# Four mixed layers on eight cores: the last layer's experts placed inside its attention block, and 4-bit units moved between engines

## The chip, the cores and the metric

One Trainium2 chip, all eight cores, no communication between them. Two cores share a batch element: both compute three layers for it in full, and the last layer's outputs for half of the positions each (two tiles of 128). The metric is the device time in microseconds of the slowest core; lower is better.

## The reference

Input x is 4 x 512 x 256. Each of four layers computes

```python
xn = layernorm(x); s = attn_i(xn); g = silu(ffn_i(xn)); x = x + s * g
```

with a different pair each time:

- Layer 0: a selective scan (Mamba, 16 states, inner width 256) and 8 experts of width 128, two per token.
- Layer 1: a gated delta rule (16 value heads of 128, a causal convolution of width 4 on q, k and v) and an MLP of width 2048 whose weights are packed 4-bit codes with a scale for each 32 values.
- Layer 2: linear attention with 16 heads, and 16 experts of width 176 with two shared ones.
- Layer 3: latent attention (16 heads, causal) and two experts of width 512, one with gelu, one with relu; a token takes the one whose score is higher.

A 4-bit code has three magnitude bits m and a sign; the magnitudes are 0, 0.5, 1, 1.5, 2, 3, 4, 6. Twice the magnitude is m + relu(m - 4) + relu(2m - 12).

## The kernel before, in words

All is float32 with features on partitions, or tokens on partitions, 128 at a time. Every layer is one or more blocks: in a block each engine runs a list of its own, in order, with semaphores between the lists; blocks are parted by a barrier of all engines (`end_of_iteration`, L40, which also clears the semaphores). The order of each list is written out by hand.

**4-bit units.** The packed weights of layer 1 come in four turns of six units (gate, up, down, low and high codes), each 128x512 values. VectorE extracts magnitude and sign bits (`take_unit`, L227, two steps), ScalarE makes relu(m - 4), relu(2m - 12) and the sign (`unpack_unit`, L238, three activations), GpSimd copies, adds twice, scales the sign and multiplies (`finish_unit`, L249, one cast and four two-input steps). Buffers exist twice, so a unit waits for the unit two before it. `EARLY_UNITS` = 4 (L267) units of turn 0 are unpacked in layer 0, the other two beside layer 1's first inverse; units of later turns beside the second inverse of the turn before. SP loads codes with `load_codes` (L216), which waits for the units whose buffer it fills.

**Layer 0** (`mamba_and_experts`, L270). Before the scan loop VectorE's list is: norm, take units 0 and 1, `small(0)` (a softplus step L575 and `log1p_small`, L71, of four steps), maxima, `small(1)`, `routing` (L551), take unit 2, `join(0)` (`log1p_join`, L78, five steps, then two more), `hidden(0)`, take unit 3, `join(1)`; then 32 scans (L632) with products and expert sums between. GpSimd's list is: finish unit 0, two subtractions for the rows of B and C (L515, L518), finish units 1 to 3, then the 32 products (L530) that the scans consume. ScalarE unpacks units 0 and 1 after it has kept the turned rows, 2 and 3 between rows and silu. TensorE runs the experts of the layer beside the scans.

**Layer 1's start** (`delta_rule_and_mlp`, L946). TensorE: gate rows, projections of four q/k tiles (L1130), running sums (L1118), their transposition, decay rows (L1148). VectorE: norm, the `same` tables, a wait for two small loads, then gates, conv(0) (L1772, three steps of shifted multiply-add from a bank), rates, sums, rows of sums (which signal `crow`), decay of the start, conv(1) to conv(3). ScalarE: gates, taps 0 and 1, decay of the start, taps 2 and 3, decays (L1495 to L1501), then silu and square per tile (L1469, L1476). GpSimd's first work is the triangles (L1653), after the first `build_l`.

**Layer 3** (`latent_attention`, L2154, then `two_experts`, L2528). Attention runs 32 units (16 heads, 2 tiles): scores, maxima (VectorE), exponentials (ScalarE), normalised (VectorE), turned by TensorE (L2251), copied by ScalarE, attended (L2264). After the loop TensorE turns units 30 and 31, attends head 14, projects tile 0 with all but the last head pair (`out`, L2271), attends head 15, and projects the rest; ScalarE copies the two result banks to `s_own` (L2428). Barrier. Then a block that only waits for the weights (issued at the start of the attention block), barrier, and the experts' block: 8 up products (L2561; four matmuls of 128x256 each) through three banks with the scores after the first, ScalarE's gelu and relu (L2580), two down products (L2570; 16 matmuls each), VectorE's bias, mask and sum (L2594 to L2602), ScalarE's silu (L186), `update_of_row` (L189: both tiles times `s_own`, then both added). Barrier. SP stores both tiles with one DMA (L2665).

## Time and profile before

| | us |
|---|---|
| median of 3 runs | 988.03 (987.17 to 1024.98) |
| the profiled execution, its own time | 985.2 |
| its span, core 0, the slowest (others 970.5 to 982.7) | 983.5 |
| busy in the span: TensorE / VectorE / ScalarE / GpSimd | 804.6 / 649.0 / 487.6 / 299.1 |
| mean granted TensorE clock, core 0 | 0.932 of full |

Busy time counts computing instructions, so an engine that waits for a semaphore is idle. "[idle before <-releaser]" in a timeline names what ended the idle time ahead of an instruction.

### The profile page before, as it was taken

How to read it: one execution, taken by the hardware profiler on the slowest of the kernel's cores; microseconds unless marked ns; L12 is line 12 of the kernel's file. 1: busy time of each engine (PE TensorE's matmuls, PEld its weight loads, DVE VectorE, ACT ScalarE, POOL GpSimd, SP SyncE). 2: the span in 40 equal slices, each digit the busy share in tenths (PEclk: the TensorE clock that was granted, in tenths of full speed). 3: DMA queues.
4: the chain of work that ended last, by engine and by line, in shares of the span. 5: the costliest groups of instructions: out<-in, count | busy, mean ns of one | idle time of the engine just before them, and what ended most of it. 6: DMA issues, size and time to landing. Idle time of an engine off the chain costs nothing. (4 is left out here: it accounts for less than half of the span.)

```text
span 983.5 us, 12601 instructions; the slowest of 8 cores (970.5 to 983.5 us)
## 1 busy us (share of the span) xinstructions
PE 804.6 (82%) x4083; PEld 600.0 (61%) x4083; DVE 649.0 (66%) x1421; ACT 487.6 (50%) x974; POOL 299.1 (30%) x364
## 2 busy tenths in 40 slices
PE   4559976489888798987898887998776899799986
PEld 2224433257876667865577755797554688667765
DVE  4999986587755686645977558764333666668831
ACT  4466622855655655558465565633321433345532
POOL 3684520059760463820548504600020000000000
PEclk9779996699999999999999999999877999899998
DMA  7000003003000003000020030000077700200000
GB/s 193 11 0 1 1 0 114 1 0 108 23 1 22 0 1 110 22 1 23 0 109 22 1 95 0 2 1 1 1 234 263 235 1 1 97 1 1 1 1 11
DMA packets 17297, 42.00 MB, mean 43 GB/s; under 512 B 7376, under 2 KB 8688, under 8 KB 15184
## 3 DMA queue, kind: packets, MB, share of 16 engines
q1 hardware_dynamic: 15568, 30.86, 9.9%
q0 software_dynamic: 1664, 10.34, 3.0%
q8 instruction: 33, 0.54, 0.2%
q14 instruction: 32, 0.26, 0.1%
HBM read 36.67 MB, written 0.26 MB: 38 GB/s over the span
## 5 line engine op out<-in xcount | busy, mean ns | idle before, releaser
L1772 DVE SCALAR_TENSOR_TENSOR dr_qkv<-bank,dr_cw,dr_qkv 128x511 f32<-128x511 f32 (+2 forms) x96 | 71.3, 747 | 9.2 <-ACT dr_qkv L1464 6.9
L1653 POOL TENSOR_SCALAR_AFFINE_SELECT dr_L<-dr_L 128x512 f32<-128x512 f32 x16 | 10.2, 636 | 220.7 <-DVE dr_L L1790 220.7
L1194 PE MATMUL bank<-dr_W,dr_X 128*128 128x128 f32 x384 | 52.7, 280 | 24.4 <-DVE dr_W L1820 24.4
L1194 PEld LDWEIGHTS bank<-dr_W,dr_X 128*128 128x128 f32 x384 | 48.0, 191 | 37.5 <-DVE dr_W L1820 33.8
L1526 ACT ACTIVATE dr_X<-bank 128x256 f32<-128x256 f32 x96 | 35.5, 382 | 71.1 <-PE bank L1180 71.1
L1130 PE MATMUL bank<-xn_fm,dr_wq 128*128 128x512 f32 x128 | 63.1, 621 | 3.7 <-DVE dr_A L1803 3.7
L1680 POOL COPY dr_Lc<-dr_L 128x256 f32<-128x256 f32 x96 | 53.4, 612 | 8.6 <-PE bank L1184 8.6
L765 PE MATMUL bank<-e_part,e_w 128*128 128x512 f32 (+1 forms) x200 | 53.8, 414 | 0.8 <-DVE shared L931 0.8
L530 POOL TENSOR_TENSOR ma_dbx<-ma_u,ma_b_row 128x512 f32<-128x512 f32 x32 | 43.6, 1371 | 34.7 <-DVE ma_h L632 34.7
L342 PE MATMUL bank<-ma_hc,ident 128*128 128x512 f32 x64 | 37.0, 665 | 13.0 <-DVE ma_hc L595 13.0
L632 DVE TENSOR_TENSOR_SCAN ma_h<-ma_da,ma_dbx 128x512 f32<-128x512 f32 x32 | 45.7, 1430 | 2.3 <-POOL ma_dbx L530 1.3
L1332 PE MATMUL bank<-dr_wo,dr_o 128*128 128x256 f32 x128 | 33.6, 408 | 16.5 <-DVE dr_o L1915 16.5
L765 PEld LDWEIGHTS bank<-e_part,e_w 128*128 128x128 f32 (+1 forms) x200 | 38.2, 200 | 8.9 <-DVE shared L931 1.2
L1820 DVE TENSOR_TENSOR dr_W<-bank,dr_same 128x256 f32<-128x256 f32 x96 | 37.8, 415 | 8.4 <-PE bank L1184 7.5
L1332 PEld LDWEIGHTS bank<-dr_wo,dr_o 128*128 128x128 f32 x128 | 24.7, 201 | 25.1 <-DVE dr_o L1915 20.7
L1130 PEld LDWEIGHTS bank<-xn_fm,dr_wq 128*128 128x128 f32 x128 | 23.5, 198 | 24.9 <-issue 19.7
L838 ACT ACTIVATE e_hp<-shared 128x512 fp32r<-128x512 f32 (+1 forms) x25 | 15.8, 632 | 45.5 <-DVE shared L931 45.5
L2335 POOL MEMSET mla_wv<- 128x512 f32 x1 | 0.5, 526 | 119.1 <-POOLq L49 119.1
L1833 DVE TENSOR_TENSOR dr_Yb<-dr_Ya,bank 128x256 f32<-128x256 f32 x48 | 20.2, 422 | 22.3 <-PE bank L1194 21.7
L1156 PE MATMUL bank<-dr_qkv 128*128 128x128 f32 x128 | 22.8, 344 | 14.6 <-DVE dr_qkv L1963 14.6
L1464 ACT ACTIVATE dr_qkv<-bank,dr_cw 128x512 f32<-128x512 f32 x32 | 22.0, 689 | 25.3 <-PE bank L1130 24.8
L1234 PE MATMUL bank<-xn_fm,nv_wgt 128*128 128x256 f32 x128 | 33.0, 380 | 0.0
(386 smaller groups left out, 2282.6 us busy)
## 6 DMA issues: line engine op xcount, KB each, us to landing
e_w<-in_e_w POOLq DMA_DIRECT2D x4, 1328.0 KB, 14.2
dr_wq<-in_dr_wq SPq DMA_DIRECT2D x4, 1024.0 KB, 6.5
e_w<-in_e_w POOLq DMA_DIRECT2D x1, 2560.0 KB, 23.9
e_w<-in_e_w SPq DMA_DIRECT2D x1, 2048.0 KB, 13.2
dr_wg<-in_dr_wg SPq DMA_DIRECT2D x4, 512.0 KB, 7.6
dr_wo<-in_dr_wo SPq DMA_DIRECT2D x4, 512.0 KB, 4.0
mla_wo<-in_mla_wo SPq DMA_DIRECT2D x1, 2048.0 KB, 9.9
mla_wqn<-in_mla_wqn SPq DMA_DIRECT2D x1, 1536.0 KB, 9.5
```

The source lines that it names most:

```text
L342: pe.matmul(y_ps[k][:], ident[:], hc[:, i % 4, :], start=(n == 0), stop=(n == NS - 1)).then_inc(sig["y_used"], 1)
L530: pool.tensor_tensor(dbx[:, i % 4, :], u[:, k, :], b_row[:, n % 3, :], ALU.mult).then_inc(sig["dbx"], 1)
L632: dve.tensor_tensor_scan(h[:, i % 2, :], da[:, i % DA, :], dbx[:, i % 4, :], 0.0, ALU.mult, ALU.add).then_inc(sig["h"], 1)
L765: last = pe.matmul(out, l, r, start=(q == 0), stop=(q == len(terms) - 1))
L1130: last = pe.matmul(ps[TILE[i]][:], wq[:, k, i * P:(i + 1) * P], xn_fm[:, k, :], start=(k == 0), stop=(k == K2 - 1))
L1194: last = pe.matmul(ps[WB[j]][:, HW + q * P:HW + (q + 1) * P], X[:, j, q, :], W[:, j, of_pair(q)], start=True, stop=True)
L1234: last = pe.matmul(ps[MLP][:, n * HS:(n + 1) * HS], w_[:, gi % 2, k, f * P:(f + 1) * P], xn_fm[:, k, z_ * HS:(z_ + 1) * HS], start=(k == 0 ...
L1332: last = pe.matmul(out_cols, o[:, c % 2, h, :], wo[:, h, :], start=(h == 0), stop=(h == HG - 1))
L1526: act.activation(X[:, j].rearrange("p q n -> p (q n)"), ps[XB[j]][:, 0:HW], ACT.Copy).then_inc(sig["xt"], 1)
L1680: pool.tensor_copy(Lc[:, j, s - 1, :].rearrange("p (h n b) -> p h n b", h=HG, n=1 << s), L[:, c].rearrange("p h (b two n) -> p h two n b", ...
L1772: ins = dve.scalar_tensor_tensor(out=qkv[:, i, n:], in0=ps[TILE[i]][:, 0:S - n], scalar=cw[:, i, 3 - n:4 - n], in1=qkv[:, i, n:], op0=ALU. ...
L1820: dve.tensor_tensor(blocks(W[:, j]), blocks(ps[WB[j]][:, 0:HW]), bc(same[s - 1][:], 2, 1 << s), ALU.mult).then_inc(sig["w"], 1)
```

## The change

It has three parts.

1. Layer 3: the experts' block is gone. Its up products, scores and down products are put into TensorE's list after the attention's loop, between the last two turns and the last two attends, relu expert first; out() of both tiles comes last, with all head pairs at once. The up products go through banks 4, 0, 2 and 3. ScalarE's activations and VectorE's sums follow in the same block. Each tile of x is updated from the bank with the attention's result (no `s_own`), and stored by itself as soon as it is there.
2. Layer 0: `EARLY_UNITS` is 2, not 4. Units 0 and 1 are made by ScalarE (m/2 and a quarter-scaled sign, two copies) and VectorE (four two-input steps), none by GpSimd.
3. Layer 1: units 2 and 3 are taken by VectorE ahead of the gates, unpacked by ScalarE after the gates and after tap(2), finished by GpSimd as the first thing, behind a wait for `crow`. conv(0) and the wait for two small loads stand after the decay of the start.

```diff
 def finish_unit(pool, v, turn, u):
-    nv, n, nib, r_ = v["sig"], turn * NV_UNITS + u, u % 2, u % 2
+    n, nib, r_ = turn * NV_UNITS + u, u % 2, u % 2
+    nv, m = v["sig"], n - EARLY_UNITS
...
-    pool.wait_ge(nv["mag"], n + 1)
+    pool.wait_ge(nv["mag"], m + 1)
...
+def halve_unit(act, v, u):
+    nv = v["sig"]
+    act.wait_ge(nv["sgn"], u + 1)
+    act.activation(v["hi4"][:, u, :], v["m"][:, u, :], ACT.Copy, scale=0.5)
+    act.activation(v["sgn"][:, u, :], v["sg"][:, u, :], ACT.Copy, scale=-0.25, bias=1.0).then_inc(nv["part"], 1)
+
+def whole_unit(dve, v, u, st):
+    nv, to = v["sig"], v["wgt"][:, 0, u, :]
+    half, sgn = v["hi4"][:, u, :], v["sgn"][:, u, :]
+    dve.wait_ge(nv["part"], u + 1)
+    st.mark(dve.tensor_tensor(sgn, sgn, v["scale"][:, 0, :], ALU.mult))
+    st.link(dve.scalar_tensor_tensor(out=to, in0=half, scalar=2.0, in1=half, op0=ALU.max, op1=ALU.add))
+    st.link(dve.scalar_tensor_tensor(out=to, in0=to, scalar=6.0, in1=to, op0=ALU.max, op1=ALU.add))
+    dve.scalar_tensor_tensor(out=to, in0=to, scalar=8.0, in1=sgn, op0=ALU.subtract, op1=ALU.mult).then_inc(nv["done"], 1)
+
-EARLY_UNITS = 4
+EARLY_UNITS = 2
...
@@ layer 0, ScalarE
                 keep_turned(act, g)
-                unpack_unit(act, packed, 0, 0)
-                unpack_unit(act, packed, 0, 1)
+                for unit in range(EARLY_UNITS):
+                    halve_unit(act, packed, unit)
...
-                unpack_unit(act, packed, 0, 2)
                 row_of_b(0)
                 silu(0)
                 row_of_b(1)
-                unpack_unit(act, packed, 0, 3)
@@ layer 0, GpSimd
-                finish_unit(pool, packed, 0, 0)
-                pool.wait_ge(packed["sig"]["done"], 1)
...
-                pool.wait_ge(sig["rest2"], 1)
-                for unit in range(1, EARLY_UNITS):
-                    finish_unit(pool, packed, 0, unit)
@@ layer 0, VectorE
-                take_unit(dve, packed, 0, 0)
-                take_unit(dve, packed, 0, 1)
+                for unit in range(EARLY_UNITS):
+                    take_unit(dve, packed, 0, unit)
+                for unit in range(EARLY_UNITS):
+                    whole_unit(dve, packed, unit, eo)
...
                 routing()
-                take_unit(dve, packed, 0, 2)
                 join(0)
                 hidden(0)
-                take_unit(dve, packed, 0, 3)
                 join(1)
@@ layer 1, ScalarE
                         gates_and_rates()
+                        unpack_unit(act, packed, 0, EARLY_UNITS)
...
                         tap(2)
+                        unpack_unit(act, packed, 0, EARLY_UNITS + 1)
                         tap(3)
@@ layer 1, GpSimd
+                pool.wait_ge(pre["crow"], 1)
+                for u in range(EARLY_UNITS, NEXT):
+                    finish_unit(pool, packed, 0, u)
@@ layer 1, VectorE
-                dve.wait_ge(pre["part"], 16 * len(steady))
+                for u in range(EARLY_UNITS, NEXT):
+                    take_unit(dve, packed, 0, u)
...
                         gates()
-                        dve.wait_ge(sig["cw_in"], 16)
-                        conv(0)
                         rates()
                         running_sums()
                         rows_of_sums()
                         decay_of_start()
-                        for i in range(1, QK):
+                        dve.wait_ge(sig["cw_in"], 16)
+                        dve.wait_ge(pre["part"], 16 * len(steady))
+                        for i in range(QK):
                             conv(i)
@@ layer 3, SP
+                for t in range(CHQ):
+                    sp.wait_ge(te["new"], t + 1)
+                    sp.dma_start(d["out"][:, t, :], x_own[:, t, :]).then_inc(store, 16)
@@ layer 3, TensorE
+                pe.wait_ge(te_sem["weights"], 16 * len(te_pairs))
+                pe.wait_ge(sig["e"], NU - 2)
+                expert_up(0)
+                expert_up(1)
                 turn(NU - 2)
+                expert_up(2)
                 turn(NU - 1)
+                expert_up(3)
                 attend(NH - 2)
-                most = range(NP - 1)
-                pe.wait_ge(sig["ot"], NP - 1)
-                out(0, most)
+                expert_up(4)
+                expert_up(5)
                 attend(NH - 1)
-                out(1, most)
+                expert_up(6)
+                expert_up(7)
+                expert_scores()
+                expert_down(0, 1)
+                expert_down(1, 0)
+                pe.wait_ge(sig["pt"], NU - 1)
                 pe.wait_ge(sig["ot"], NP)
                 for t in range(CHQ):
-                    out(t, [NP - 1])
+                    out(t, range(NP))
@@ layer 3, ScalarE
+                attended(NP - 2)
+                act.wait_ge(te_sem["weights"], 16 * len(te_pairs))
+                expert_hidden(0)
+                expert_hidden(1)
                 turned(NU - 2)
+                expert_hidden(2)
                 turned(NU - 1)
-                attended(NP - 2)
+                expert_hidden(3)
+                expert_hidden(4)
+                expert_hidden(5)
                 attended(NP - 1)
-                for t in range(CHQ):
-                    act.wait_ge(sig["y_ps"], t + 1)
-                    act.activation(s_own[:, t, :], y_bank[t][:, 0:D], ACT.Copy)
+                expert_hidden(6)
+                expert_hidden(7)
+                gates_of_row(act, te, gate, lambda t: acc[:, t, :], lambda t: act.wait_ge(te["acc"], t + 1))
@@ layer 3, VectorE, after normalise(NU - 1): scores, masks, biases and sums as in two_experts, then
+                for t in range(CHQ):
+                    dve.wait_ge(te["up_silu"], t + 1)
+                    dve.wait_ge(sig["y_ps"], t + 1)
+                    dve.tensor_tensor(gate[:, t, :], gate[:, t, :], y_bank[t][:, 0:D], ALU.mult).then_inc(te["gs"], 1)
+                    dve.wait_ge(te["gs"], t + 1)
+                    dve.wait_ge(g["own_sig"]["picked"], CHQ * SHARERS)
+                    dve.tensor_tensor(x_own[:, t, :], x_own[:, t, :], gate[:, t, :], ALU.add).then_inc(te["new"], 1)
@@ the program
-                        sp.dma_start(d["out"], g["x_own"][:]).then_inc(main["store"], 16)
-                        sp.wait_ge(main["store"], 16)
+                        sp.wait_ge(main["store"], 16 * CHQ)
```

The new TensorE helpers, cut to what orders them:

```python
def expert_up(u):
    e, f = ORDER[u]                    # (1, 0..3), then (0, 0..3)
    if u >= 4:
        pe.wait_ge(te["h"], u - 3)
...
def expert_down(n, e):
    pe.wait_ge(te["h"], FT * (n + 1))
    if n == 0:
        pe.wait_ge(sig["ot"], NP - 1)
```

## Rows read from the trace of the kernel before

**Rows 1.** Busy time in stretches: stretch, length, PE, PEld, DVE, ACT, POOL, clock, DMA.
```profile
36.10:56.00 19.90, 7.69 (x15) 2.84 (x15) 19.31 (x18) 13.54 (x18) 15.37 (x11) 0.78 0.00 0
57.00:79.80 22.80, 17.43 (x43) 8.50 (x43) 21.34 (x25) 12.27 (x17) 15.70 (x11) 0.76 0.00 1
79.80:142.00 62.20, 56.19 (x154) 26.75 (x152) 56.43 (x76) 34.51 (x46) 26.19 (x21) 0.97 0.00 0
...
958.00:984.00 26.00, 16.63 (x72) 14.16 (x72) 4.90 (x15) 7.44 (x13) 0.00 (x0) 0.84 0.03 11
```

**Rows 2.** Timeline of the first layer, VectorE: start, length, instruction [idle before, releaser].
```profile
20.62 0.86 DVE L575 TENSOR_SCALAR ma_wz<-ma_az 128x512 f32<-128x512 f32 x1 [7.26 <-ACT ma_az L453]
...
27.14 0.41 DVE L575 TENSOR_SCALAR ma_wz<-ma_az 128x512 f32<-128x512 f32 x1
...
28.99 4.04 DVE L75 SCALAR_TENSOR_TENSOR ma_dt<-ma_dt,ma_az 128x512 f32<-128x512 f32 x3
...
35.63 0.42 DVE L234 TENSOR_SCALAR nv_m<-nv_code 128x512 int32<-128x512 int32 x1
...
36.30 0.68 DVE L80 SCALAR_TENSOR_TENSOR ma_wz<-ma_wz,ma_az 128x512 f32<-128x512 f32 x1
...
40.43 1.64 DVE L84 TENSOR_TENSOR ma_dt<-ma_dt,ma_wz 128x512 f32<-128x512 f32 x1
...
57.08 2.17 DVE L632 TENSOR_TENSOR_SCAN ma_h<-ma_da,ma_dbx 128x512 f32<-128x512 f32 x1 [1.25 <-POOL ma_dbx L530]
```

**Rows 3.** The same timeline: ScalarE, GpSimd and TensorE in the first layer.
```profile
15.18 0.62 ACT L246 ACTIVATE shared<-nv_sg 128x512 f32<-128x512 int32 x1
...
17.31 1.26 POOL L259 TENSOR_TENSOR nv_wgt<-nv_wgt,shared 128x512 f32<-128x512 f32 x1
...
21.28 1.21 POOL L515 TENSOR_TENSOR ma_rest<-ma_xp,ma_rows 32x512 f32<-32x512 f32 x1
...
27.02 3.60 PE L368 MATMUL bank<-xn_fm,e_w 128*128 128x512 f32 x4 [3.51 <-DMA e_w<-in_e_w]
```

**Rows 4.** Timeline of the second layer's start: ScalarE, VectorE, GpSimd.
```profile
175.07 1.14 ACT L1495 ACTIVATE dr_A<-bank,dr_ncum 128x128 f32<-128x128 f32 x4 [1.72 <-PE bank L1148]
175.10 6.76 DVE L1772 SCALAR_TENSOR_TENSOR dr_qkv<-bank,dr_cw,dr_qkv 128x511 f32<-128x511 f32 x9
...
184.69 0.61 ACT L1469 ACTIVATE dr_qkv<-dr_qkv 128x512 f32<-128x512 f32 x1
...
194.09 0.64 POOL L1653 TENSOR_SCALAR_AFFINE_SELECT dr_L<-dr_L 128x512 f32<-128x512 f32 x1 [60.56 <-DVE dr_L L1790]
```

**Rows 5.** One line's instructions over the span: the conv steps, min/median/max ns.
```profile
L1772 DVE SCALAR_TENSOR_TENSOR dr_qkv<-bank,dr_cw,dr_qkv x96: 739/748/750, 166.6 to 632.9; 128x511 f32<-128x511 f32 x32, 128x510 f32<-128x510 f32 x32, 128x509 f32<-128x509 f32 x32
```

**Rows 6.** Groups by line, 945 to 984 us, TensorE: count, busy us, mean ns, idle.
```profile
L2271 PE MATMUL bank<-mla_wvo,mla_oT 128*128 128x256 f32 x32 | 7.2, 379 | 0.0
...
L2570 PE MATMUL bank<-te_wb,te_h 128*128 128x256 f32 x32 | 7.1, 379 | 0.0
...
L2264 PE MATMUL bank<-mla_PT,mla_kvz 128*128 128x256 f32 (+1 forms) x16 | 2.9, 327 | 0.0
...
L2251 PE MATMUL bank<-ident,mla_pr 128*128 128x128 f32 x10 | 1.7, 284 | 1.6 <-DVE mla_pr L2460 1.6
...
L2551 PE MATMUL bank<-te_wg,own_fm 128*128 128x2 f32 x8 | 0.9, 241 | 0.0
```

**Rows 7.** Timeline of the last layer's end.
```profile
944.98 0.60 PE L2251 MATMUL bank<-ident,mla_pr 128*128 128x128 f32 x4
...
953.79 4.05 PE L2271 MATMUL bank<-mla_wvo,mla_oT 128*128 128x256 f32 x18
...
969.49 7.07 PE L2570 MATMUL bank<-te_wb,te_h 128*128 128x256 f32 x32
...
979.70 0.76 DVE L196 TENSOR_TENSOR x_own<-x_own,te_gate 128x256 f32<-128x256 f32 x2
981.07 0.35 SPq L2665 DMA_DIRECT2D out<-x_own  x1
```

More of the change, by code:

```diff
@@ L1689, in _ @@
                     if gi == 0:
-                        for u in range(EARLY_UNITS, NU):
+                        for u in range(NEXT, NU):
                             finish_unit(pool, packed, 0, u)
@@ L2151, in latent_weights, with last_layer @@
     return (first, pairs), (second, pairs2), w
-def latent_attention(nc, g, d, weights, last):
+def last_layer(nc, g, d, weights, last, store):
     NH, DN, DR, DV, QL, KL = 16, 128, 64, 128, 192, 64
@@ L2188, in latent_attention @@
         turn_bank = lambda u: ps[(1, 5)[u % 2]]
-        y_bank = [ps[0], ps[2]]
+        te = signals(nc, ctx, "te", "lg lc m m1 up h down y z acc up_silu gs new")
+        te_sem, te_pairs, te_wg, te_wa, te_wb, te_ba, te_bb = last
+        FT = 2 * D // P
+        te_h, te_lc, te_m = sb("te_h", [P, 2, FT, SQ]), sb("te_lc", [P, CHQ, 2]), sb("te_m", [P, 2, CHQ])
+        te_y, acc, gate = sb("te_y", [P, 2, CHQ, D]), sb("te_acc", [P, CHQ, D]), sb("te_gate", [P, CHQ, D])
+        x_own = g["x_own"]
+        UP = lambda u: ps[(4, 0, 2, 3)[u % 4]][:, 0:SQ]
+        LG, DOWN, y_bank = ps[5], {1: ps[6], 0: ps[4]}, [ps[0], ps[1]]
+        ORDER = [(1, f) for f in range(FT)] + [(0, f) for f in range(FT)]
         LAG = 4
@@ new lines, in _ @@
+                dve.wait_ge(te["down"], 1)
+                for t in range(CHQ):
+                    dve.tensor_tensor(te_y[:, 1, t, :], DOWN[1][:, t * D:(t + 1) * D], te_bb[:, 1, :], ALU.add).then_inc(te["y"], 1)
+                dve.wait_ge(te["m1"], 1)
+                for t in range(CHQ):
+                    dve.wait_ge(te["y"], t + 1)
+                    dve.tensor_scalar(te_y[:, 1, t, :], te_y[:, 1, t, :], te_m[:, 1, t:t + 1], None, ALU.mult).then_inc(te["z"], 1)
+                dve.wait_ge(te["down"], 2)
```

135 lines of the change are left out of this document (49 added, 86 removed).

## Prediction

> **What bounds the kernel now.** I read the busy time of each engine in stretches first, then the timeline of the three stages that the change touches, for the last one also its groups by line. The layers stand one behind another with barriers between, so a microsecond taken out of the chain of one stage comes off the end. No engine bounds the whole; each stage is read for itself.
>
> *First layer, its start.* From 36.1 to 56.0 us VectorE is busy for 19.31 of 19.9 us, TensorE for 7.69 [rows 1]: VectorE's list is the chain. But its instructions are longer than they need be. A step with two inputs in SBUF, 128x512, takes 0.68 us (L80) or 1.64 us (L84); the four-step `log1p_small` of tile 1 with its softplus step needs 27.14 to 33.03 [rows 2]. The long ones lie where GpSimd works on the 4-bit units, with steps of 1.26 us and more that have two inputs too [rows 3]. So three units on GpSimd, four such steps each, cost VectorE 0.95 us per step. When VectorE is through, the first scan still waits 1.25 us for GpSimd's product, and starts at 57.08. Before 20.62, VectorE was idle for 7.26 us [rows 2]: free room.
>
> *Second layer, its start.* The decays of the first tiles start on ScalarE at 175.07, after 1.72 us of idle; VectorE runs nine conv steps in 6.76 us from 175.10; ScalarE wants the last of these tiles at 184.69; GpSimd first works at 194.09, idle for 60 us before [rows 4].
>
> *Last layer, its end.* TensorE turns, attends and projects until 957.84, then there is a barrier; the experts' up products come, partly at the 1.2 GHz level (mean granted 0.84 from 958 to 984 [rows 1]), the down products until 976.56, six small VectorE steps until 980.46, a barrier, and the store, issued at 981.07 [rows 7]. The chain is TensorE up to 976.56, then VectorE.
>
> **The change part by part.**
>
> *(a) First layer: units 0 and 1 on VectorE, units 2 and 3 gone from it.* VectorE gets four two-input steps per unit, eight in all; at 0.68 and 0.03 of gap that is 5.7 us. This form (the same tile twice, a fused maximum) is not in the trace; it is bounded by 0.68 and 1.64 [rows 2]. I take 0.68, since GpSimd stands still beside it but for one subtraction of 1.21 us [rows 3]. They start when ScalarE has halved unit 0, which costs it two copies, not three activations. Its third activation for unit 0 stood at 15.18 [rows 3], so the unit is ready at 15.2, and VectorE ends at 15.2 + 5.7 + 0.9 (that subtraction in the way) = 21.8. Of these 6.6 us 5.4 lie in the idle before 20.62; 1.2 do not.
>
> From 21.8 on: `small(0)` is 2 steps with one input of 0.41 (L575, 27.14 [rows 2]) and 3 of 0.68, with gaps 3.05; maxima 0.6; GpSimd's second subtraction in the way 0.7; `small(1)` 3.05; the routing 2.6 as before (33.03 to 35.63); `join(0)` 7 two-input steps, 5.04; the hidden product 0.6; `join(1)` 5.04, with one product of GpSimd for the first scan, which is now possible early, in the way, 0.95. That makes 21.6, so the first scan starts at 43.4 and not at 57.08 [rows 2]: **13.7 us** earlier. The four `take` steps (0.33 apart, from 35.63) are gone from it, and the wait of 1.25.
>
> What else could be late there: TensorE begins expert 0 at 27.02, released by its weights' DMA, for 3.60 us [rows 3]; the up product and a spread follow, then ScalarE's row copy, a table load and silu(0), some 8 us behind the gate: 35.0. VectorE wants it at 36.8: 1.8 us of slack. Bounds of (a): 10 (silu late by 2, locks twice as dear) and 15 (no lock in the way).
>
> The 32 scans behind it keep their pace: VectorE is busy for 56.43 of 62.2 us there [rows 1].
>
> *(b) Second layer: units 2 and 3.* VectorE's four take steps come before the gates, where it waits for data: nothing. ScalarE gets twice three activations: the first three between gates and the first tap, where it waits for TensorE; the next three (0.6 apart, 1.9 us) before tap(3) and the decays, covered by the idle of 1.72 at 175.07 [rows 4]: **0.2 us** late; 1.9 if that cover is gone. SP's wait for two units done, ahead of its code loads, is met earlier than before. GpSimd starts on its units when the rows of sums are there, about 174.6, for 2 x 5 steps of 1.26, to 187.2, and is free before 194.09; behind it queue only the triangles. conv(0) goes behind the sums, so VectorE has four tiles to convolve from 175.1, at 2.25 each 9.0 us, to 184.1; ScalarE wants the last one at 184.9. The conv steps read a bank and took 739 to 750 ns in all 96 cases, beside GpSimd or not [rows 5]. Cost 0, at worst 1.5. The move of conv(0) by itself gains nothing: TensorE comes to the sums only after all projections. Bounds of (b): 0 and 3.5 later.
>
> The Trainium skill, "Perfetto Trace Analysis", section Optimizing Scalar/DVE Operations, says that where VectorE is saturated, moving work off it to ScalarE or "even GPSIMD" may make sense, but that the port which GpSimd and VectorE share may undo this. By its first half alone (a) would be 5.7 us slower than before; 1.64 beside 0.68 says that the second half decides here. "SBUF — State Buffer", section SBUF: two separate sides, calls the port an exclusive lock, the loser blocked for the whole instruction: then each GpSimd step left in the way costs 1.26 and not 0.95, and the gain would be about 1 us less.
>
> *(c) Last layer.* TensorE's work now runs on from 945.6, the end of the turn of unit 29 (944.98 and 0.60 [rows 7]). Its sum: the up products, 32 of the form and count of the down products, 7.1 at full clock; scores 0.9; two turns 1.1 (1.7 less the 0.6 of unit 29); two attends 2.9; down 7.1; out 7.2 [rows 6]: 26.3, to 971.9 instead of 976.56. ScalarE follows one product behind; it loads the table for Gelu while TensorE attends, and its last hidden tile is ready near 957, the down product that needs it starts near 961. The turn of unit 30 is issued 0.9 us later, behind two up products; only ScalarE waits for it, and the attend that needs its copy comes 5 us later. Sums, masks and silu of both tiles end near 967, before out(1): hidden. On the path stay one product and one addition of 0.38 each (0.76 for two [rows 7]) with signals, 0.9: 972.8. That piece was 3.9 us before, 976.56 to 980.46. The last tile's store is issued then, not 0.6 us later behind a barrier; the barriers that are left run beside the transfer. From issue to end it was 983.5 - 981.07 = 2.4, so the end is at 975.2: **8.3 us** earlier, 4.7 + 3.0 + 0.6. Bounds: 5 (barriers outlast the transfer, stalls of 2.5 between up products) and 9.5.
>
> Sum: 13.7 - 0.2 + 8.3 = 21.8. The profiled execution of 985.2 (span 983.5) would be 963.4. The median of the runs is 988.03, 2.8 more, an ordinary spread of 0.3%; I put the forecast on it: 966.2.
>
> **The rivals.**
>
> *R1, another chain holds the first layer.* For: the slack is only 1.8 us, and a DMA's landing, two table loads and products at the low clock stand in it. Against: ScalarE loses six activations and VectorE's delays reach it less. Price: 3 to 5 of the 13.7 us; 970.
>
> *R2, the last layer gives little.* Up products push turns and attends, ScalarE works in a new order with a table load in it, and out() of both tiles, 7.2 us, stands at the very end, where before most of it filled the wait for the last turned tile. Against: a sum of 26.3 has room for all that, and each wait listed is met. Price: 4 us; 970.
>
> *R3, slower: the clock.* In the scans' loop the granted clock is 0.76 of full in the first 22.8 us and 0.97 then; at 0.97 TensorE is busy for 56.19 of 62.2 us [rows 1], so at the 1.2 GHz level it could not keep up: a group of four scans, 10.6 us, would take some 8 us more. The level rose after some time in the loop. If it stays low for three groups longer, the gain is gone; with four the time is 966.2 + 33 = 999. Against: TensorE has the same products ahead of the loop as before, only closer together.
>
> *R4, more.* For that same reason the low level may end earlier: 3 us more, 963 to 961.
>
> **How the numbers follow.** Forecast 0.62, R1 0.17, R2 0.13, R3 0.04, R4 0.04. The forecast's own range is 963 to 969. The whole goes from 961 (R4) to 973 (R1 and R2 at full price); R3 is left out. 2% of 988.03, about what a measurement of this kernel can tell from no change, is at 968.3. Below it lie 0.87 of the forecast, a quarter of R1 and R2, all of R4: 0.54 + 0.07 + 0.04, so 0.65 faster, 0.31 within, 0.04 slower.
>
> **What would show it.** Right: the first scan starts at 42.5 to 44.5, and of the joins' fourteen steps one or two are over 0.7; in the second layer the decays follow an idle near 0 and GpSimd is through before its first triangle; in the last TensorE has no hole over 0.5 us between turn(29) and out(1), at a granted clock of 1.00, and the last store is issued 1 us after TensorE's end. Wrong: a first scan after 47 with VectorE waiting in the joins; conv steps over 0.75; a hole in the last 26 us; a clock under 0.9 in the loop after its first 23 us.

## The result, and the profile after

The changed kernel took **962.94 us**, the median of four runs, beside 987.6 for the kernel before on the same chip; the ratio is 0.975, its 95% interval 0.9715 to 0.9785. The forecast was 966.2 (961 to 973). The profiled execution took 961.69 (span 960.0, core 2, the slowest), and its forecast was 963.4, so 23.5 us were won where 21.8 were expected. Some executions of either kernel fall into a slower state, in which cores of one die run at a lower granted clock; ratios and intervals here leave them out.

The slowest core is another one now (0 before, 2 after). From the one to the other the first scan came 12.7 us earlier, the loop behind it took 1.1 less, the stretch from there to turn(29) 0.1 more, and the end 9.9 less: 23.5. The stretch of some 790 us between layer 0's end and turn(29), most of which the change does not touch, differs by over 10 us from core to core in either kernel (786.7 to 797.2 before, 786.6 to 797.2 after), so a stage is read on all eight cores, from its own start. Mean over the cores, in brackets lowest and highest, all read from the timelines:

| us | before | after |
|---|---|---|
| start of the first scan | 57.4 (56.3-58.3) | 43.4 (42.4-44.4) |
| from there to layer 0's sum into `x_res` | 90.1 (89.4-91.0) | 90.1 (89.7-91.4) |
| from there to layer 1's first triangle | 45.3 (43.5-46.5) | 45.2 (43.2-46.5) |
| from turn(29) to the end of the span | 37.5 (36.81-38.53) | 28.6 (28.60-28.62) |

Layer 0 gave 14.0 us and kept them, layer 1's start gave nothing back, and the last layer gave 8.9 in the mean (9.9 from core 0 before to core 2 after).

The first scan depends on more than the work ahead of it: ScalarE keeps the turned input (L154) only after layer 0's loads have landed, and that was at 13.2 us in the mean before and at 13.7 after. The rows, first core 0 before, then core 2 after:

```profile
13.01 1.06 ACT L154 ACTIVATE xn_fm<-bank 128x512 f32<-128x512 f32 x2
...
14.41 1.07 ACT L154 ACTIVATE xn_fm<-bank 128x512 f32<-128x512 f32 x2
```

Counted from there, the first scan starts after 44.3 us (44.06 to 44.59) before and after 29.8 (29.65 to 29.98) in the changed kernel: the work itself became 14.5 us shorter, and 0.5 of it was lost to a later input. This count repeats (29.8 again in the changed kernel's second profile and in the run with layers 0 and 1 alone), so the experiments on layer 0 below use it.

All rows of the changed kernel below are of core 2. First the busy time in stretches that answer to [rows 1]: VectorE's joins ahead of the first scan, the first part of the loop, its rest, the last layer.

```profile
33.10:44.30 11.20, 5.83 (x16) 2.33 (x15) 10.79 (x16) 8.65 (x10) 1.27 (x1) 1.00 0.00 0
44.40:67.20 22.80, 17.59 (x43) 8.62 (x44) 20.98 (x27) 14.25 (x21) 15.84 (x11) 0.78 0.01 1
67.20:134.00 66.80, 58.11 (x165) 27.07 (x163) 61.48 (x82) 34.97 (x47) 26.00 (x21) 1.00 0.00 0
931.90:956.90 25.00, 24.95 (x127) 21.82 (x125) 5.58 (x18) 9.71 (x19) 0.00 (x0) 1.00 0.02 6
```

VectorE is as busy in the joins as before (10.79 of 11.2 us), but needs 0.67 us for one of its 16 instructions and not 1.07 for one of 18: it did not get more room, its instructions became short. GpSimd's 15.37 us beside them are 1.27. On this core the loop starts with nearly the same piece at the low clock as on core 0 before (0.78 beside 0.76 over 22.8 us); six of the other cores have 0.85 there, where before all eight lay between 0.76 and 0.82. In the last row TensorE is busy for 24.95 of 25.0 us, at a granted clock of 1.00.

The timeline of VectorE in the first layer, as [rows 2]:

```profile
16.54 0.69 DVE L282 TENSOR_TENSOR shared<-shared 128x512 f32<-128x512 f32 x1 [2.44 <-ACT shared L273]
...
20.53 1.52 DVE L284 SCALAR_TENSOR_TENSOR nv_wgt<-nv_wgt 128x512 f32<-128x512 f32 x1
...
23.01 0.43 DVE L591 TENSOR_SCALAR ma_wz<-ma_az 128x512 f32<-128x512 f32 x1 [0.23 <-ACT ma_az L474]
...
23.93 2.97 DVE L75 SCALAR_TENSOR_TENSOR ma_dt<-ma_dt,ma_az 128x512 f32<-128x512 f32 x3
...
33.11 0.68 DVE L80 SCALAR_TENSOR_TENSOR ma_wz<-ma_wz,ma_az 128x512 f32<-128x512 f32 x1
...
36.01 0.69 DVE L84 TENSOR_TENSOR ma_dt<-ma_dt,ma_wz 128x512 f32<-128x512 f32 x1
...
38.67 1.45 DVE L80 SCALAR_TENSOR_TENSOR ma_wz<-ma_wz,ma_az 128x512 f32<-128x512 f32 x1
...
44.39 1.22 DVE L646 TENSOR_TENSOR_SCAN ma_h<-ma_da,ma_dbx 128x512 f32<-128x512 f32 x1
```

Step L84, 1.64 before, takes 0.69. Three places are still stretched, and each stands beside one of GpSimd's three steps that are left (20.20 and 23.70, the subtractions, and 38.30, the first product). ScalarE, GpSimd and TensorE beside it, as [rows 3]:

```profile
35.00 0.60 ACT L494 ACTIVATE e_sg<-bank 128x512 f32<-128x512 f32 x1
...
20.20 1.30 POOL L532 TENSOR_TENSOR ma_rest<-ma_xp,ma_rows 32x512 f32<-32x512 f32 x1 [19.68 <-ACT ma_rows L467]
...
38.30 1.27 POOL L544 TENSOR_TENSOR ma_dbx<-ma_u,ma_b_row 128x512 f32<-128x512 f32 x1 [13.39 <-DVE ma_u L602]
...
27.76 3.36 PE L389 MATMUL bank<-xn_fm,e_w 128*128 128x512 f32 x4 [0.96 <-DMA e_w<-in_e_w]
```

silu(0) (L494) ends at 35.60; VectorE takes its result at 38.07. The start of the second layer, as [rows 4]:

```profile
161.62 1.14 ACT L1511 ACTIVATE dr_A<-bank,dr_ncum 128x128 f32<-128x128 f32 x4
...
161.94 8.99 DVE L1794 SCALAR_TENSOR_TENSOR dr_qkv<-bank,dr_cw,dr_qkv 128x511 f32<-128x511 f32 x12
...
171.24 0.61 ACT L1485 ACTIVATE dr_qkv<-dr_qkv 128x512 f32<-128x512 f32 x1
...
161.19 0.63 POOL L255 CAST nv_wup<-nv_m 128x512 f32<-128x512 int32 x1 [40.08 <-DVE dr_crow L1777]
...
171.80 1.27 POOL L265 TENSOR_TENSOR nv_wup<-nv_wup,shared 128x512 f32<-128x512 f32 x1
...
180.65 0.64 POOL L1674 TENSOR_SCALAR_AFFINE_SELECT dr_L<-dr_L 128x512 f32<-128x512 f32 x1 [7.58 <-DVE dr_L L1812]
```

The decays start with no idle time ahead of them, GpSimd is through at 173.07 and waits 7.58 us for its first triangle, and twelve conv steps beside it take 749 ns each. The end, as [rows 7]:

```profile
931.36 0.60 PE L2313 MATMUL bank<-ident,mla_pr 128*128 128x128 f32 x4
931.79 1.89 PE L2240 MATMUL bank<-own_fm,te_wa 128*128 128x256 f32 x8
...
942.79 7.15 PE L2258 MATMUL bank<-te_wb,mla_te_h 128*128 128x256 f32 x32
949.78 7.07 PE L2333 MATMUL bank<-mla_wvo,mla_oT 128*128 128x256 f32 x32
...
956.96 0.42 DVE L2620 TENSOR_TENSOR mla_te_gate<-mla_te_gate,bank 128x256 f32<-128x256 f32 x1 [2.57 <-PE bank L2333]
957.41 0.43 DVE L2623 TENSOR_TENSOR x_own<-x_own,mla_te_gate 128x256 f32<-128x256 f32 x1
...
954.41 3.79 SPq L2230 DMA_DIRECT2D out<-x_own  x2
```

From 931.96 to 956.85 TensorE has no hole at all; VectorE ends 0.99 later, at 957.84, the second store is issued at 957.87, and the span ends 2.1 us after that.

### The profile page after: what moved, and what is told of

Read it like the earlier page. It is cut to its first block and busy times, and to the rows that moved or that the text cites. A ratio compares the mean times of both kernels' runs of the same rounds, so it can differ in the third digit from the quotient of the medians.

```text
span 960.0 us, 12556 instructions; the slowest of 8 cores (950.4 to 960.0 us)
## 1 busy us (share of the span) xinstructions
PE 800.3 (83%) x4083; PEld 596.3 (62%) x4083; DVE 643.4 (67%) x1429; ACT 485.0 (51%) x970; POOL 282.6 (29%) x354
## 3 DMA queue, kind: packets, MB, share of 16 engines
q1 hardware_dynamic: 15712, 30.86, 10.6%
## 5 line engine op out<-in xcount | busy, mean ns | idle before, releaser
L1674 POOL TENSOR_SCALAR_AFFINE_SELECT dr_L<-dr_L 128x512 f32<-128x512 f32 x16 | 10.2, 636 | 169.0 <-DVE dr_L L1812 169.0
L363 PE MATMUL bank<-ma_hc,ident 128*128 128x512 f32 x64 | 35.9, 645 | 11.3 <-DVE ma_hc L611 11.3
L1348 PEld LDWEIGHTS bank<-dr_wo,dr_o 128*128 128x128 f32 x128 | 24.5, 199 | 25.1 <-DVE dr_o L1937 20.7
L1146 PEld LDWEIGHTS bank<-xn_fm,dr_wq 128*128 128x128 f32 x128 | 23.5, 198 | 24.2 <-issue 19.8
L1172 PE MATMUL bank<-dr_qkv 128*128 128x128 f32 x128 | 22.0, 334 | 14.5 <-DVE dr_qkv L1985 14.5
L1480 ACT ACTIVATE dr_qkv<-bank,dr_cw 128x512 f32<-128x512 f32 x32 | 22.1, 689 | 23.8 <-PE bank L1146 23.3
L940 DVE TENSOR_TENSOR shared<-shared,bank 128x512 f32<-128x512 f32 (+1 forms) x25 | 17.2, 687 | 23.6 <-PE bank L779 21.8
## 6 DMA issues: line engine op xcount, KB each, us to landing
e_w<-in_e_w POOLq DMA_DIRECT2D x4, 1328.0 KB, 16.5
```

The lines of the kernel that those rows point to most:

```text
L363: pe.matmul(y_ps[k][:], ident[:], hc[:, i % 4, :], start=(n == 0), stop=(n == NS - 1)).then_inc(sig["y_used"], 1)
L1146: last = pe.matmul(ps[TILE[i]][:], wq[:, k, i * P:(i + 1) * P], xn_fm[:, k, :], start=(k == 0), stop=(k == K2 - 1))
L1348: last = pe.matmul(out_cols, o[:, c % 2, h, :], wo[:, h, :], start=(h == 0), stop=(h == HG - 1))
L1480: act.activation(qkv[:, i, :], ps[TILE[i]][:], ACT.Copy, scale=cw[:, i, 3:4]).then_inc(sig["tap0"], 1)
```

## The experiments

Twelve runs were made, in three groups, each group on one chip: eleven other kernels, and the changed one again. There the kernel before took some 999 us (medians 1009.99, 999.33 and 998.33 over all executions), not 987.6; times are therefore given as a ratio to the kernel before beside them. The ratios are too uncertain to tell most of these kernels apart, so what is concluded rests on stages. The changed kernel once more, in the last group, had its first scan at 42.6 in the mean, 29.8 after the turned input; 28.6 from turn(29) to the end on every core; and a ratio of 0.976.

**The last layer alone, the first two alone.** The kernel before with part 1 of the change, and with parts 2 and 3.

> Only the last layer is changed; layers 0 and 1 are those of the kernel before. My theory: the parts of the change are independent, since barriers stand between the layers. From the end of turn(29) to the end of the span 37.9 us before; here 28 to 28.5 as in the changed kernel, so 9.5 us less, and the time is 977 to 979. The rival: part of the last layer's gain in the changed kernel came from earlier layers (another phase of the clock, weights that had landed longer ago); then this stage takes over 30 us here and the time is above 981.

> Only layers 0 and 1 are changed; the last layer is that of the kernel before. My theory: the first scan starts at 42.4 to 44.4 as in the changed kernel, the residual of layer 0 is written some 13 us earlier than before (134 and not 147.3 on core 2), the decays of layer 1 are 12 to 14 us earlier, and the time is 973 to 975. The rival: the gain of the first layer is partly lost in the later layers (they run at another clock or wait for transfers), and the time is above 978; the sum of this gain and of the last layer's would then fall short of the 24.7 us of the whole.

Part 1 alone: ratio 0.988 (0.9793 to 0.9967), 28.6 us (28.60 to 28.70) from turn(29) to the end, first scan at 57.3. Parts 2 and 3 alone: ratio 0.986 (0.9716 to 1.0005), first scan at 42.6, first triangle 45.0 after the residual, the last stage 36.8 to 38.5 as before. Each stage has the changed kernel's length where it is changed and the old one where it isn't, which shows that the parts don't depend on one another. The totals agree with that (1.2% and 1.4%, the whole 2.5%) but show little, as the second interval holds no change at all. One thing in the second run was not expected: on four cores (0, 1, 6 and 7) layer 0's loop took 98 to 99 us, not 90. Two windows of its loop, core 0 and then core 2:

```profile
52.00:140.00 88.00, 82.53 (x199) 38.71 (x197) 73.93 (x98) 44.23 (x59) 32.41 (x26) 0.82 0.00 1
...
52.00:133.00 81.00, 71.81 (x199) 33.86 (x197) 73.23 (x98) 43.96 (x59) 32.18 (x26) 0.98 0.00 1
```

At a mean clock of 0.82 TensorE is busy for 82.53 us with the work of 71.81, in a stretch that became 7 us longer, while VectorE has the same 73 to 74 us of work. It showed again on four cores of the run with the up products behind, and on none of the changed kernel's eight, twice. What brought it about is open.

**Units 2 and 3 back in layer 0.** Is it the units that moved to VectorE, or the ones that left?

```diff
 @@ layer 0, ScalarE
+                unpack_unit(act, packed, 0, 2)
                 row_of_b(0)
                 silu(0)
                 row_of_b(1)
+                unpack_unit(act, packed, 0, 3)
 @@ layer 0, GpSimd, behind the subtractions
+                for unit in range(WHOLE_UNITS, EARLY_UNITS):
+                    finish_unit(pool, packed, 0, unit)
 @@ layer 0, VectorE
+                take_unit(dve, packed, 0, 2)
                 join(0)
                 hidden(0)
+                take_unit(dve, packed, 0, 3)
                 join(1)
```

> The changed kernel, but units 2 and 3 are taken, unpacked and finished in layer 0 again (eight two-input steps of GpSimd behind the subtractions), while units 0 and 1 stay on VectorE. My theory: the port that both engines share is what cost layer 0. Steps of the joins and of log1p_small beside GpSimd's take 1.6 us again, not 0.69; eight of them cost VectorE 8 x 0.95 = 7.6, four take steps 1.3, the first scan waits for unit 3 again 1 us: it starts 8 to 10 us later, at 52 to 54, layer 1 is 0 to 1 us faster, the time is 970 to 973. The rival: the gain came from units 0 and 1 filling VectorE's idle time and from GpSimd's early start; then the two units stay beside other work, the first scan starts before 47 and the time is 963 to 966.

The first scan starts at 53.4 (52.9-54.1); counted from the turned input after 40.0, 10.3 later than in the changed kernel; ratio 0.979 (0.9687 to 0.989), too wide to tell the cases apart. VectorE and GpSimd, core 2:

```profile
36.32 1.64 DVE L84 TENSOR_TENSOR ma_dt<-ma_dt,ma_wz 128x512 f32<-128x512 f32 x1
...
52.97 2.17 DVE L654 TENSOR_TENSOR_SCAN ma_h<-ma_da,ma_dbx 128x512 f32<-128x512 f32 x1 [1.25 <-POOL ma_dbx L550]
...
37.37 1.71 POOL L261 TENSOR_TENSOR shared<-shared 128x512 f32<-128x512 f32 x1
...
49.63 1.53 POOL L265 TENSOR_TENSOR nv_wup<-nv_wup,shared 128x512 f32<-128x512 f32 x1
```

Eight of the joins' steps take 1.63 to 1.64 again, two more 0.98 and 1.09, and the wait of 1.25 is back. From the end of the routing to the first scan it is 21.5 us (31.5 to 52.97) where the changed kernel needs 11.3 (33.11 to 44.39): the joins take 4.1 and 3.5 more, four take steps 1.3, the wait 1.25, together 10.2. So 10.3 of the 14.5 us by which layer 0's start became shorter come from the two units that left. The other 4.2 are the difference between this run and the kernel before, which is that VectorE makes units 0 and 1 itself in its idle stretch and GpSimd doesn't.

**Spare work on GpSimd.** The changed kernel, with steps on a spare tile behind GpSimd's subtractions, which nobody waits for and which wait for nobody but themselves.

```diff
+                pool.memset(spare[:, 0, :], 0.0).then_inc(sig["spare0"], 1)
...
+                for j in range(8):
+                    if j >= 2:
+                        pool.wait_ge(sig["spare1"], j - 1)
+                    pool.tensor_tensor(spare[:, 1 + j % 2, :], spare[:, 0, :], spare[:, 0, :], ALU.add).then_inc(sig["spare1"], 1)
 # the second: range(12), pool.tensor_copy(spare[:, 1 + j % 2, :], spare[:, 0, :])
 # the third:  range(20), pool.memset(spare[:, 1 + j % 2, :], 0.0)
```

> The changed kernel, and eight more steps of GpSimd on a spare tile in layer 0, right behind its two subtractions: two inputs in SBUF, 128x512 each, read and written by nobody else. My theory: the port of the two engines is what counts, not what GpSimd computes. A two-input step of VectorE beside such a step takes 1.6 us instead of 0.69; of eight steps from 26 to 38 us some fall beside TensorE-fed or small instructions, so five to eight of VectorE's steps are stretched by 0.95 us, the first scan starts 5 to 7.6 us later than 43.4, at 48 to 51, and the time is 968 to 971. The rival: VectorE's long steps came from waits on the data of GpSimd and ScalarE for the units; then spare steps cost nothing, the first scan starts at 43 to 44, and the time is 963.

> As the run with eight spare two-input steps of GpSimd, but with twelve spare copies of 128x512 (one input in SBUF). If the port is taken for a whole instruction, whatever it reads, each copy (0.74 to 0.95 us in the kernel before) stretches one step of VectorE by at least half of itself, and the first scan starts 4 to 8 us later than 43.4. If only a second input needs the shared port, VectorE's steps stay at 0.69 and the first scan at 43 to 44.

> As the run with eight spare two-input steps of GpSimd, but with twenty spare memsets of 128x512, which read nothing. If the port is shared for reads alone, the first scan starts at 43 to 44. If writes take it too, VectorE's two-input steps beside a memset are stretched by the memset's length and the first scan starts over 3 us later.

Eight two-input steps: first scan at 47.2 (46.3-48.6). Twelve copies: 45.7 (44.5-46.5). Twenty memsets: 49.8 (48.7-50.4). Counted from the turned input these are 34.3, 32.6 and 37.0 us, so 4.6, 2.9 and 7.2 later than in the changed kernel: the memsets cost the most. The totals (ratio 0.977, 0.9718 to 0.9819, for the first; one execution each of the others) can't show this. Of the first two, core 3; first the two-input steps:

```profile
23.67 10.72 POOL L543 TENSOR_TENSOR ma_spare<-ma_spare 128x512 f32<-128x512 f32 x8
...
22.03 3.70 DVE L75 SCALAR_TENSOR_TENSOR ma_dt<-ma_dt,ma_az 128x512 f32<-128x512 f32 x3
...
27.01 1.14 DVE L73 TENSOR_SCALAR ma_dt<-ma_az 128x512 f32<-128x512 f32 x1
28.19 4.30 DVE L75 SCALAR_TENSOR_TENSOR ma_dt<-ma_dt,ma_az 128x512 f32<-128x512 f32 x3
```

then the copies:

```profile
24.27 9.52 POOL L543 COPY ma_spare<-ma_spare 128x512 f32<-128x512 f32 x12
...
28.07 3.00 DVE L75 SCALAR_TENSOR_TENSOR ma_dt<-ma_dt,ma_az 128x512 f32<-128x512 f32 x3
```

Three L75 steps take 2.14 with GpSimd still, 3.00 beside copies of 0.79 each, 4.30 beside two-input steps of 1.34: in the mean a step of VectorE then lasts a little longer than one of GpSimd (1.00 and 1.43). No data pass between the two, so the rival (waits on the units' data) falls. The expected 5 to 7.6 was too much because only five of VectorE's large steps met the spare ones: 0.73 (3.70 against 2.97 in the changed kernel, where one subtraction stands in the way as here), 0.7 (L73) and 2.16 make 3.6. Two steps on a few values (L573, L583) add 0.3 each; the rest of GpSimd's 10.7 us lay beside small instructions that were not stretched. L73 is a step with one input, 0.43 alone: one-input steps are stretched too, and the copies, which have one input themselves, do it as well. So neither case of the run with the copies was right: they stretch VectorE, but by 0.29 a step of L75, less than half a copy. The SBUF page of the Trainium skill ("SBUF — State Buffer", section Who interferes with whom) says that a VectorE instruction with two inputs in SBUF contends with GpSimd instructions that read SBUF; the trace agrees, 1.43 for a step of L75 where it is 0.71 alone.

The memsets, core 2:

```profile
22.54 2.98 DVE L75 SCALAR_TENSOR_TENSOR ma_dt<-ma_dt,ma_az 128x512 f32<-128x512 f32 x3
...
25.97 7.59 DVE L573 TENSOR_SCALAR e_nm<-e_m 128x4 f32<-128x4 f32 x1
26.05 7.78 DVE L599 TENSOR_SCALAR ma_wz<-ma_az 128x512 f32<-128x512 f32 x1
33.86 0.43 DVE L73 TENSOR_SCALAR ma_dt<-ma_az 128x512 f32<-128x512 f32 x1
34.32 2.14 DVE L75 SCALAR_TENSOR_TENSOR ma_dt<-ma_dt,ma_az 128x512 f32<-128x512 f32 x3
```

GpSimd's twenty run from 24.15 to 33.53. Neither case came out as written. The two-input steps are not touched by them (2.98 for three, against 2.97 in the changed kernel), as the Trainium skill says in that section of a GpSimd instruction that only writes. But a one-input step on four values, issued at 25.97, ends only when the last memset has ended, and the next, normally 0.43, with it. The same two rows, 6.7 to 7.8 long, stand on every core. So a series of writes kept a one-input instruction waiting for the whole series, whereas beside a series of two-input steps such instructions got in (L573, 0.17 in the changed kernel, took 0.46 there and L599 0.41, core 3). Why the one and not the other is not settled: no run varied the gap between the memsets.

**The order and the store in the last layer.**

```diff
 @@ layer 3, TensorE: ScalarE's list in the same order
-                expert_up(0)
-                expert_up(1)
                 turn(NU - 2)
-                expert_up(2)
                 turn(NU - 1)
-                expert_up(3)
                 attend(NH - 2)
-                expert_up(4)
-                expert_up(5)
                 attend(NH - 1)
-                expert_up(6)
-                expert_up(7)
+                for u in range(8):
+                    expert_up(u)
 @@ the other run: layer 3, SP, and the block behind it
-                for t in range(CHQ):
-                    sp.wait_ge(te["new"], t + 1)
-                    sp.dma_start(d["out"][:, t, :], x_own[:, t, :]).then_inc(store, 16)
...
+                        sp.dma_start(d["out"], g["x_own"][:]).then_inc(main["store"], 16)
+                        sp.wait_ge(main["store"], 16)
```

> The changed kernel, but in the last layer the eight up products stand behind both attends instead of between turns and attends; ScalarE's list follows that order. My theory: the up products fill TensorE's wait for the last turned tiles (the maxima, exponentials, sums and copies of the last two units). Without them TensorE stands still for 3 to 5 us between turn(29) and attend(15), so this stage takes 31 to 33 us and not 28; the time is 3 to 5 us longer, 966 to 968. The rival: the gain of the last layer is that of the barriers and of the block that is gone, and the order inside is worth under 1 us: 963 to 964, with no hole over 0.5 us in TensorE.

> The changed kernel, but both tiles are stored by one DMA behind the last block's barrier, as in the kernel before. My theory: the store by tile is worth 0.6 to 1 us: from VectorE's last step to the end of the span 2.16 us in the changed kernel, 3.0 to 3.1 here, and the stage from turn(29) to the end 29.5 and not 28.6. The rival: the last store is bound by its own latency and the barrier ran beside it anyway, so the stage stays at 28.6 to 28.8.

With the up products behind the attends the stage takes 30.7 us (30.67 to 30.70), 2.1 more: less than the 3 to 5 of my theory, more than the rival's 1. TensorE on core 1:

```profile
932.78 0.41 PE L2313 MATMUL bank<-ident,mla_pr 128*128 128x128 f32 x2 [1.01 <-DVE mla_pr L2533]
933.86 0.66 PE L2313 MATMUL bank<-ident,mla_pr 128*128 128x128 f32 x4 [0.66 <-DVE mla_pr L2533]
```

These are the only holes, 1.7 us; attend(15) needs ScalarE's copy of the last turned unit, and attend(14) covers that by itself, which I had counted as a stall. With one store behind the barrier the stage takes 29.9 (29.90 to 29.96), 1.3 more, where 0.9 was expected (core 2):

```profile
957.41 0.42 DVE L2620 TENSOR_TENSOR x_own<-x_own,mla_te_gate 128x256 f32<-128x256 f32 x1
958.84 0.35 SPq L2696 DMA_DIRECT2D out<-x_own  x1
```

The issue comes 1.0 us after VectorE's end, against 0.03 in the changed kernel, and the span ends 2.4 us after the issue, as in the kernel before, where one tile alone takes 2.1. That is the 1.3. The totals (971.94 to 989.22 in four executions with the up products behind, one of 978.66 with the single store) scatter too much to show 1 or 2 us. Order and store make 3.4 of the last layer's 8.9 us; the rest, which no run takes apart, goes with the barriers and the block that are gone and with the low clock of some cores before.

**Can it be made faster?** Two ideas, both at the start of layer 1. TensorE's gate rows and projections run partly at the low clock, after it has stood idle, so more matmuls that nobody reads were put ahead of them (and a few ahead of layer 0's loop). And VectorE stands idle there for 4.5 us until TensorE has projected all four tiles; so the running sums go between the projections.

```diff
 @@ layer 1, TensorE ("warm": also 2 x 8 such matmuls around spread_b(3) of layer 0)
+                for _ in range(16):
+                    pe.matmul(ps[7][:, 0:P], ident[:], ident[:], start=True, stop=True)
                 turn_rows(pe, g)
+                for _ in range(8):
+                    pe.matmul(ps[7][:, 0:P], ident[:], ident[:], start=True, stop=True)
 @@ layer 1, TensorE ("early sums")
                         for i in range(QK):
+                            if i == 2:
+                                running_sums()
                             project(i)
-                        running_sums()
```

> The changed kernel, with 40 more matmuls of 128x128 on TensorE that nobody reads, in time in which it stands idle: 8 ahead of and 8 behind the spread that precedes the first reduce of layer 0's loop, 16 at the start of layer 1's block, 8 behind its turned rows. My theory: the granted clock falls when TensorE has been idle and rises again only after work, so layer 1's gate rows (3.59 us) and sixteen projections (9.6 us) run partly at 1.2 GHz; with TensorE busy ahead of them they run at 2.4 GHz, the running sums come 3 to 4 us earlier and with them the decays; the loop of layer 0 gains 0 to 1 us. The time is 959 to 960. The rival: the extra work delays TensorE's list or does not raise the clock; the decays come no earlier after the residual than 25 to 27.5 us, and the time is 963 or more.

> The changed kernel, with layer 1's running sums and their transposition ahead of projection 2 on TensorE instead of behind projection 3. My theory: VectorE stands idle for 4.5 us there (153.8 to 158.2 on core 2) until TensorE has projected; with the sums earlier the rows of sums are ready some 3.5 us sooner, VectorE convolves from 158.5 and not 161.9, the decays start 1.5 to 2 us earlier and the first triangle 2 to 3.5 us earlier after the residual; the time is 960. The rival: ScalarE's list (taps 2 and 3, unpacking, decays, activations in order) sets the pace there; then the first triangle comes less than 1 us earlier and the time stays.

> The run with the early running sums, and the extra matmuls ahead of and behind layer 1's turned rows (24 of them; none in layer 0). My theory: both gains add up, the first triangle comes 4 to 6 us earlier after the residual than in the changed kernel, and the time is 957 to 959. The rival: what the warm clock gives in the projections is given back while TensorE waits for the squares (its clock falls earlier there, as in the run with 40 extra matmuls, which kept 1 to 2.4 of 3 us); then the time is that of the run with the early sums alone, within 1 us.

> The changed kernel itself, to have its time beside the two versions with early sums on the same chip. Theory: 963, first scan at 43.4, 28.6 us from turn(29) to the end on every core; the early sums beat it by 2 to 5 us. Rival: it is within 1 us of them.

| from layer 0's residual, us, mean (range) | to the decays | to the first triangle |
|---|---|---|
| the changed kernel again | 25.6 (24.5-26.7) | 44.3 (43.0-45.3) |
| warm | 23.1 (22.6-23.8) | 41.7 (40.8-42.5) |
| early sums | 24.1 (23.5-25.1) | 42.9 (42.3-44.1) |
| both | 23.4 (22.9-23.9) | 41.9 (41.4-42.4) |

That the extra matmuls did raise the clock shows in TensorE's gate rows and projections, on core 2; first the changed kernel again:

```profile
141.41 3.59 PE L1127 MATMUL bank<-nv_acc,xn_fm 128*128 128x32 f32 x16 [1.27 <-ACT xn_fm L154]
144.81 8.97 PE L1146 MATMUL bank<-xn_fm,dr_wq 128*128 128x512 f32 x16
```

then "warm":

```profile
143.82 1.87 PE L1136 MATMUL bank<-nv_acc,xn_fm 128*128 128x32 f32 x16
145.53 7.11 PE L1155 MATMUL bank<-xn_fm,dr_wq 128*128 128x512 f32 x16
```

From the residual to the decays the granted clock was 0.65 to 0.74 on the eight cores of the changed kernel again and 0.86 to 0.93 in "warm". In the first 22.8 us of layer 0's loop the extra matmuls left no low clock on five cores, one of them core 4:

```profile
42.80:65.60 22.80, 17.22 (x59) 9.03 (x60) 21.45 (x26) 14.48 (x21) 15.68 (x11) 1.00 0.00 1
```

The loop of this core took 89.75 us, that of core 2 of the changed kernel, with 0.78 in the same piece, 89.73: the low clock at the loop's start cost nothing.

Both ideas work where they are applied, and they don't add up: 2.6, 1.4 and 2.4 us to the first triangle, where the early sums were expected to bring 2 to 3.5. (The kernels with an unchanged layer 1 differ among themselves by 1.2 us in this mean, 43.9 to 45.2 in eight executions; all three versions lie below them.) In the last group the changed kernel took 974.2 us, that with early sums 974.3 (within 1 us, as the rival had it), that with both 970.6 (ratio to the kernel before 0.972, 0.9668 to 0.9775); warm alone, in the group before, had 0.981 (0.9722 to 0.9887). So the version with both is the fastest of its group, by 3.6 us in the median, but its interval holds 0.976, the changed kernel's: that it is faster end to end is not shown, only that the stage is shorter. None of the three brought the total that was expected of it, and the 4 to 6 us in the stage that I expected of both together did not come.

## Why the prediction was right, and where it was off

The time came out 3.3 us under the forecast: inside the range of 961 to 973, and just below (by a tenth of a microsecond) the likeliest case's own range of 963 to 969. Part of how close it came is luck. The forecast was worked out for core 0, and from core 0 before to core 2 after part (a) gave 12.7 us, not 13.7; 1.1 came from the loop, for which nothing was forecast (90.8 us on core 0 before, 89.7 on core 2 after; the first had a granted clock of 0.97 in the rest of its loop, the second 1.00; both kernels have cores of either kind, and in the mean the loop did not change); and (c) gave 9.9, not 8.3.

*(a) First layer, 13.7 forecast, 14.0 measured in the mean.* The mechanism is the one named: units_23_back shows the price of the two units that left, pool_two that GpSimd's traffic and not its results is what VectorE pays. The close number is again partly luck: counted from the turned input it is 14.5, and the input came 0.5 later than before. From the first halved unit to the first scan I had 28.2 us (15.2 to 43.4), and it took 27.5 to 27.9 on the eight cores. GpSimd's three steps in the way cost 0.83, 0.83 and 0.76, not 0.9, 0.7 and 0.95, and the stretched form itself, taken at 0.68, has 0.69. The start of that piece was put at 15.2, and ScalarE's halves were ready at 14.9 to 16.5 (16.5 on core 2, whose first scan, at 44.39, comes last of the eight), depending on when the loads had landed. What I read past is that steps with one input are stretched as well: in the kernel before L73 takes 1.26 and 1.37, in the changed one 0.43. silu had 2.5 us of slack, not 1.8, so R1 did not happen. What an exclusive lock, as the Trainium skill describes it ("SBUF — State Buffer", section SBUF: two separate sides), would have cost, 1.26 for each step left in the way, did not show: VectorE's step was issued when GpSimd's had run for 0.2 to 0.4 us, and took 0.8 longer than alone. Nor does it show beside a whole series: there VectorE and GpSimd pass one step each in 1.43 to 1.48 us, where the two lengths alone, 0.71 and 1.26, one after the other would make 1.97. The two engines hinder each other, but part of the two steps still ran side by side.

*(b) Second layer, 0.2 later forecast, 0.1 earlier measured*, within the spread of the cores. The cover was as named; of slack, VectorE was done with the last tile 0.3 us before ScalarE took it, not 0.8.

*(c) Last layer, 8.3 forecast, 9.9 measured* (38.5 on core 0 before, 28.6 after). The step that missed is TensorE's sum, 26.3 us, which took 24.9. I added the busy times of groups; but in the profile the matmuls of one group begin before those of the one ahead have ended. In the changed kernel the twelve groups from 931.79 on have 26.8 us of busy time and last 25.1, 0.16 less at each handover. The other 0.3 is the store, 2.1 from its issue to the end and not 2.4: it carries one tile and not two. On cores whose experts' block before had run at full clock, as core 1 (36.83; its 28 up products behind the scores took 6.29 us, those of core 0 7.98), the gain is 8.2: 1.7 of core 0's 9.9 us were low clock, and the new row of products ran at 1.00.

*The rivals.* R2's fear that out() at the very end costs 4 us found no hole. What R4 needed did happen on six cores, where the low clock of the loop's first 22.8 us was shorter than before (0.85), but the 3 us that I put down for it did not come: the loops of five of them take 89.7 us, as core 2's does with 0.78, and "warm" says the same. R3 did not occur in the changed kernel. Something like it exists, though: in two of the experiments four cores each had 0.81 from the loop's first 23 us on, by the mean clock some 40 us in all at the low level instead of 7 to 14. It cost them 8 to 9 us in the loop. I had put 8 us on each group of four scans, 10.6 us long; some 30 us more at the low level are nearly three groups, so that price was nearly three times too high.

## What to carry to other kernels

Where VectorE is busy all the time, look first at the length of one instruction, beside GpSimd's rows: the same form at 0.69 and at 1.64 us says that engine time is lost to a neighbour. Then taking the neighbour's work out of that stretch pays (10.3 us here for two units), and even moving work *onto* VectorE, into a stretch where it is idle, can make it finish sooner (4.2 us for two more). Small products that need no data from a chain of short dependent steps belong between these steps, and a store belongs behind each tile; here that was 2.1 and 1.3 us. Where a stage starts with a load, count it from the load's landing. And forecast a row of matmuls from the starts of groups, not from the sum of their busy times.

## What the hardware did that I had not expected

- Twenty back-to-back memsets of GpSimd held a one-input instruction of VectorE on four values for 6.7 to 7.6 us, until the last had ended, on all eight cores; two-input steps beside memsets were not slowed.
- One step of VectorE and one of GpSimd, two inputs each, passed in 1.43 to 1.48 us side by side: longer than either alone (0.71 and 1.26), shorter than both in turn.
- In two runs the granted clock of four cores lay at 0.81 from a loop's first 23 us to its end, while the four others had 0.97 to 1.00; the loop then lasted 98 to 99 us and not 90. A low clock in the first 23 us alone (0.78 instead of 1.00) cost nothing.
- Forty small matmuls in idle time brought layer 1's decays 2.5 us forward; 24 of them on top of the early sums brought 0.7 more.
